# Silu on ScalarE in place of tanh and a VectorE product, in an adaptive-layernorm block

### Which function is being tuned?

```python
mod = (silu(c) @ wmod)                      # six rows per batch: sa, ca, ga, sb, cb, gb
h = layernorm(x) * (1 + ca) + sa
q, k, v = split(h @ w_qkv.T + b_qkv)        # 16 heads of 16 channels
q = softmax(q, over channels of a head) / 4
k = softmax(k, over tokens)
x = x + ga * ((q @ (k.T @ v)) @ w_proj.T + b_proj)
h = layernorm(x) * (1 + cb) + sb
gate, up = quant(h) @ quant(w_gate).T, quant(h) @ quant(w_up).T      # 704 columns each
x = x + gb * (quant(silu(gate) * up) @ quant(w_down).T)
```

### Which lines change?

ScalarE evaluates silu from PSUM, and VectorE keeps only the product with up; the first PSUM bank is released by ScalarE. The factor of two and the instruction that took it out again are gone. On ScalarE a load of silu's table stands at the start of each step. The exponential of the first query pair moves behind the third silu, next to the second pair's; its sum on VectorE and its product on GpSimd move accordingly. Every gate_tanh in the order is a gate_silu, and every h_gate is gone.

```diff
@@ ScalarE
-            def gate_tanh(b, t):
+            def gate_silu(b, t):
                 act.wait_ge(g_ps, T * b + t + 1)
-                act.activation(ffn[:, t % 2, TANH, :], gate_ps, ACT.Tanh, scale=0.5).then_inc(h_tanh, 1)
+                act.activation(ffn[:, t % 2, SILU, :], gate_ps, ACT.Silu).then_inc(h_silu, 1)
...
             def step(b):
                 m, a = b + 1, b + 2
+                act.preload_act_table(ACT.Silu)
                 q_turned(m, 1)
                 h_magnitude(b, 2)
                 h_turned(b, 1)
                 norm_1(a, 0)
-                gate_tanh(b, 3)
+                gate_silu(b, 3)
...
                 h_magnitude(b, 3)
                 k_exp(a, 1)
                 x_magnitude(m, 1)
-                gate_tanh(m, 0)
+                gate_silu(m, 0)
                 h_turned(b, 3)
                 x_high(m, 1)
                 k_tokens(a, 0)
-                q_exp(a, 0)
-                gate_tanh(m, 1)
+                gate_silu(m, 1)
                 h_magnitude(m, 0)
                 k_tokens(a, 1)
-                gate_tanh(m, 2)
+                gate_silu(m, 2)
+                q_exp(a, 0)
                 q_exp(a, 1)
@@ VectorE
-            def h_gate(b, t):
-
-                tile = ffn[:, t % 2, :, :]
-                dve.wait_ge(h_tanh, T * b + t + 1)
-                dve.scalar_tensor_tensor(tile[:, H, :], tile[:, TANH, :], 1.0, gate_ps, ALU.add, ALU.mult
-                                         ).then_inc(h_gated, 1)
-
             def h_up(b, t):
                 tile = ffn[:, t % 2, :, :]
-                dve.wait_ge(h_gated, T * b + t + 1)
+                dve.wait_ge(h_silu, T * b + t + 1)
                 dve.wait_ge(u_ps, T * b + t + 1)
-                dve.tensor_tensor(tile[:, H, :], tile[:, H, :], up_ps, ALU.mult).then_inc(h_done, 1)
+                dve.tensor_tensor(tile[:, H, :], tile[:, SILU, :], up_ps, ALU.mult).then_inc(h_done, 1)
...
-                h_gate(m, 0)
                 h_up(m, 0)
                 q_max(a, 0)
                 qv_bias(a, 2)
                 h_scales(m, 0)
-                q_sum(a, 0)
                 x_low(m, 1)
-                h_gate(m, 1)
                 qv_bias(a, 3)
                 h_round(m, 0)
                 h_up(m, 1)
                 q_max(a, 1)
                 h_scales(m, 1)
                 kv_mask(a)
-                h_gate(m, 2)
+                q_sum(a, 0)
                 q_sum(a, 1)
                 h_round(m, 1)
@@ GpSimd
                 residual(a)
-                q_norm(a, 0)
                 h_dequant(m, 0)
                 q_sub(a, 1)
                 h_scaled(m, 1)
+                q_norm(a, 0)
                 q_norm(a, 1)
@@ TensorE
             def gate_bank_one(b, t):
                 pe.wait_ge(xTl_done, 2 * b + t // 2 + 1)
                 if t > 0 or later_than(b, 0):
-                    pe.wait_ge(h_gated, T * b + t)
+                    pe.wait_ge(h_silu, T * b + t)
                 gu_piece(b, t, 0, 0, 512)
```

More of the change, by code:

```diff
@@ L132, in adaln_block @@
         ffn = sb("ffn", [P, 2, 4, F])
-        TANH, H, Y, MAG = range(4)
+        SILU, H, Y, MAG = range(4)
         hq = sb("hq", [P, 2, FP])
@@ L213, in adaln_block @@
         xT_ps, xTh_done, xTl_done = sem("xT_ps"), sem("xTh_done"), sem("xTl_done")
-        g_ps, u_ps, h_tanh, h_gated, h_done = sem("g_ps"), sem("u_ps"), sem("h_tanh"), sem("h_gated"), sem("h_done")
+        g_ps, u_ps, h_silu, h_done = sem("g_ps"), sem("u_ps"), sem("h_silu"), sem("h_done")
         h_amax, h_scale, h_inv = sem("h_amax"), sem("h_scale"), sem("h_inv")
@@ L330, in _ @@
             sp.dma_start(wd_rows[:, :, 0:F], w_down.rearrange("(r p) k -> p r k", p=P)).then_inc(down_loaded, 16)
-            sp.wait_ge(rows_made, 5)
+            sp.wait_ge(rows_made, 4)
             sp.dma_start(rows_dram, rows[:, :, :].rearrange("b r d -> b (r d)")).then_inc(rows_stored, 16)
@@ L715, in _ @@
             k_exp(1, 1)
-            gate_tanh(0, 0)
+            gate_silu(0, 0)
             x_high(0, 1)
-            gate_tanh(0, 1)
+            gate_silu(0, 1)
             k_tokens(1, 0)
@@ L727, in _ @@
             h_magnitude(0, 1)
-            gate_tanh(0, 2)
+            gate_silu(0, 2)
             q_turned(1, 0)
@@ L774, in _ @@
             norm_2(B - 1, 0)
-            gate_tanh(B - 2, 3)
+            gate_silu(B - 2, 3)
             h_turned(B - 2, 1)
@@ L782, in _ @@
             x_magnitude(B - 1, 1)
-            gate_tanh(B - 1, 0)
+            gate_silu(B - 1, 0)
             h_turned(B - 2, 3)
-            gate_tanh(B - 1, 1)
+            gate_silu(B - 1, 1)
             x_high(B - 1, 1)
             h_magnitude(B - 1, 0)
-            gate_tanh(B - 1, 2)
+            gate_silu(B - 1, 2)
             h_magnitude(B - 1, 1)
@@ L791, in _ @@
             copy_x2(B - 1)
-            gate_tanh(B - 1, 3)
+            gate_silu(B - 1, 3)
             h_magnitude(B - 1, 2)
@@ L921, in h_scales @@
                 dve.wait_ge(h_amax, T * b + t + 1)
-                dve.tensor_scalar(hscale[:, t % 2, :], hamax[:, t % 2, :], (1 + NUDGE) / 6, 2 * FLOOR,
+                dve.tensor_scalar(hscale[:, t % 2, :], hamax[:, t % 2, :], (1 + NUDGE) / 6, FLOOR,
                                   ALU.mult, ALU.max).then_inc(h_scale, 1)
@@ L1000, in modulation_rows @@
                 dve.tensor_tensor(rows[:, 1, :], rows[:, 0, :], bp_rows[:, :], ALU.mult).then_inc(rows_made, 1)
-                dve.tensor_scalar(rows[:, 4, :], rows[:, 4, :], 0.5, None, ALU.mult).then_inc(rows_made, 1)
             w_scales(0)
@@ L1048, in _ @@
             w_round(2)
-            h_gate(0, 0)
             qv_bias(1, 1)
@@ L1055, in _ @@
             x_low(0, 1)
-            h_gate(0, 1)
             qv_bias(1, 3)
@@ L1066, in _ @@
             h_round(0, 1)
-            h_gate(0, 2)
             h_up(0, 2)
@@ L1077, in step @@
                 add_residual(m, 1)
-                h_gate(b, 3)
                 down_gate(b, 0)
@@ L1128, in _ @@
             x_scales(B - 1, 0)
-            h_gate(B - 2, 3)
             x_round(B - 1, 0)
@@ L1137, in _ @@
             x_round(B - 1, 1)
-            h_gate(B - 1, 0)
             h_up(B - 1, 0)
@@ L1141, in _ @@
             down_gate(B - 2, 2)
-            h_gate(B - 1, 1)
             x_low(B - 1, 1)
@@ L1147, in _ @@
             down_gate(B - 2, 3)
-            h_gate(B - 1, 2)
             h_up(B - 1, 2)
@@ L1151, in _ @@
             h_scales(B - 1, 2)
-            h_gate(B - 1, 3)
             h_up(B - 1, 3)
```

### What did one profiled run look like?

One profiled execution on the slowest core, in us unless ns is written; L12 is line 12 of the kernel. 1 busy time (PEld: TensorE's weight loads), 2 busy tenths in 40 slices (PEclk: granted clock), 3 DMA queues, 4 the chain that ended last, 5 costly groups with the idle time before them and its releaser, 6 DMA issues.

```text
span 488.3 us, 7006 instructions
## 1 busy us (share of the span) xinstructions
PE 421.0 (86%) x2252; PEld 357.5 (73%) x2252; DVE 428.8 (88%) x714; ACT 207.1 (42%) x369; POOL 299.5 (61%) x303
## 2 busy tenths in 40 slices
PE   1968669997989989897989898998989798979966
PEld 1647447985788868796888777886879688868954
DVE  4778989989999899989999899989998999988880
ACT  2623623545424634355333633464424533433420
POOL 4427577656475855677386656586467748595461
PEclk9978969999999999999999999999999999998987
DMA  8601111000110010100110011001010010000000
GB/s 237 220 14 45 44 43 36 9 1 11 55 54 23 0 64 0 54 21 21 43 54 21 11 54 54 21 0 61 4 54 21 15 49 11 21 2 21 34 11 32
DMA packets 17180, 18.90 MB, mean 39 GB/s; under 512 B 3456, under 2 KB 15368, under 8 KB 17168
## 3 DMA queue, kind: packets, MB, share of 16 engines
q1 hardware_dynamic: 17168, 18.74, 11.9%
HBM read 14.50 MB, written 4.24 MB: 38 GB/s over the span
## 4 chain that ended last, share of the span: by engine, by line
DVE 43%; issue 19%; POOL 16%; PE 10%; ACT 6%; DMA 1%; SPq 1%; POOLq 1%; DVEq 0%; ACTq 0%
DVE ffn L930 6%; DVE hT_l L816 4%; PE ps_d L1304 3%; DVE hamax L919 3%; DVE qv L829 3%; DVE ffn L906 3%; POOL qs L393 2%; POOL ffn L417 2%; DVE ffn L913 2%; DVE hscale L922 2%; DVE ffn L933 2%; POOL ln L367 2%; DVE xT_l L899 2%; POOL hq L422 2%; DMA hq<-in_L_ffn_w_up 1%
## 5 line engine op out<-in xcount | busy, mean ns | idle before, releaser
L1174 PE MATMUL ps_gu<-wgu_h,xT_h 128*128 128x512 f32 (+3 forms) x256 | 91.2, 356 | 9.2 <-DVE ffn L913 8.3
L1304 PE MATMUL ps_d<-wd_T,hqT 128*128 128x256 f32 x384 | 92.5, 392 | 6.0 <-DVE down_g L939 6.0
L1304 PEld LDWEIGHTS ps_d<-wd_T,hqT 128*128 128x128 f32 x384 | 72.8, 196 | 17.5 <-issue 6.4
L1176 PE MATMUL ps_gu<-wgu_h,xT_l 128*128 128x512 f32 (+3 forms) x256 | 84.3, 329 | 0.0
L1175 PE MATMUL ps_gu<-wgu_l,xT_h 128*128 128x512 f32 (+3 forms) x256 | 84.2, 329 | 0.0
L417 POOL TENSOR_TENSOR ffn<-ffn,hinv 128x704 f32<-128x704 f32 x32 | 47.1, 1473 | 31.4 <-DVE hinv L925 31.4
L422 POOL TENSOR_TENSOR hq<-ffn,hscale 128x704 f32<-128x704 f32 x32 | 45.9, 1433 | 29.1 <-DVE ffn L933 29.1
L1174 PEld LDWEIGHTS ps_gu<-wgu_h,xT_h 128*128 128x128 f32 x256 | 48.6, 190 | 15.3 <-DVE ffn L913 9.4
L1175 PEld LDWEIGHTS ps_gu<-wgu_l,xT_h 128*128 128x128 f32 x256 | 48.6, 190 | 3.1
L1176 PEld LDWEIGHTS ps_gu<-wgu_h,xT_l 128*128 128x128 f32 x256 | 48.4, 189 | 2.8
L626 ACT ACTIVATE ffn<-ps_gu 128x704 f32<-128x704 f32 x32 | 24.0, 751 | 57.2 <-PE ps_gu L1176 57.2
(11 more groups left out here) (153 smaller groups left out, 988.3 us busy)
## 6 DMA issues: line engine op xcount, KB each, us to landing
x_in<-in_L_attn_x SPq DMA_DIRECT2D x8, 512.0 KB, 3.6
rep<-mod_rows SPq DMA_DIRECT2D x8, 512.0 KB, 3.7
out<-late SPq DMA_DIRECT2D x32, 128.0 KB, 1.7
late<-in_L_wmod SPq DMA_DIRECT2D x1, 1024.0 KB, 9.1
rep_gb<-mod_rows SPq DMA_DIRECT2D x8, 128.0 KB, 2.9
w_rows<-in_L_attn_w_qkv SPq DMA_DIRECT2D x1, 768.0 KB, 5.9
wd_rows<-in_L_ffn_w_down SPq DMA_DIRECT2D x1, 704.0 KB, 8.8
ffn<-in_L_ffn_w_gate SPq DMA_DIRECT2D x1, 640.0 KB, 5.0
```

The lines of the kernel that those rows point to most:

```text
L1174: pe.matmul(dst, lh, rh, start=(i == 0), stop=False)
L1176: last = pe.matmul(dst, ll, rh, start=False, stop=(i == n - 1))
L1304: last = pe.matmul(ps_d[:, 0:D], hqT[:, t % 2, c_, :], wd_T[:, c_, :], start=(c_ == 0), stop=(c_ == FC - 1))
```

### What were the times without the change?

| | |
|---|---|
| Time, median of 3 runs | 491.23 us (491.06 to 491.41) |
| Span of the profiled execution | 488.3 us |
| VectorE (DVE) busy | 428.8 us, 88% |
| TensorE (PE) busy, matmuls | 421.0 us, 86% |
| GpSimd (POOL) busy | 299.5 us, 61% |
| ScalarE (ACT) busy | 207.1 us, 42% |
| Chain that ended last, by engine | DVE 43%, issue 19%, POOL 16%, PE 10%, ACT 6% |

### What was predicted before the run?

It took VectorE to bound the kernel where the change acts, TensorE's idle 4.55 us a step capping the gain. Some 0.8 us a step, about 5 us over six steps, plus 2 us at the end made 484 us, range 472 to 495.

### What happened to the run time?

Change in run time: +0.72%.

| | before | after |
|---|---|---|
| Time, median of 11 runs each, on one chip | 490.49 us (488.60 to 491.75) | 492.97 us (492.31 to 496.49) |
| Ratio after / before | | 1.0072, 95% interval 1.0055 to 1.0088 |
| Span of the profiled execution | 488.3 us | 491.6 us |
| VectorE busy | 428.8 us, 88% | 402.0 us, 82% |
| ScalarE busy | 207.1 us, 42% | 243.7 us, 50% |

The kernel became slower by 0.7%, although VectorE lost 27 us of work.

The account below looks back on a forecast made before the run.

Parts of the forecast that it names:

- two gate products off the chain: In each loop step, the chain of waits loses two VectorE gate products, 0.81 and 0.79 us.
- a query sum moved out of the same stretch: In each loop step, moving VectorE's query sum out of the gate products' stretch frees about another us.
- VectorE's 49.6 busy us of a step: VectorE bounds the kernel where the change acts: busy 49.63 us of a 53.30 us loop step.
- 1.28 us for the load: Behind the third silu, the table load ahead of the query exponentials is exposed and adds 1.28 us a step.
- 0.62 for the exponential: Behind the third silu, one more query exponential is exposed on ScalarE and adds 0.62 us a step.
- Four in a step, three of them hidden: ScalarE gets four 1283 ns table loads a step; only the one ahead of the query exponentials was called exposed.
- 0.8 us a step off: Net of gains and costs in the loop: some 0.8 us a step, about 5 us over six steps.
- 2 us at the end: End part: five products of 0.88 us and no exponentials; half of that, 2 us, should reach the end.
- The slower way that the prediction named: Load, exponential and GpSimd product queue behind the third silu: 3.6 us against 1.6 saved, about 503 us; slower kernel 0.19.
- The 0.19 given to a slower kernel: For the whole kernel, the chance given to a result slower by over 0.2%: 0.19.

### Why was the prediction wrong?

The kernel became slower, 492.97 us against 490.49, because one table load stands on the path of every step, while the VectorE product that was taken off had cost a step next to nothing. That load is the one ahead of the query exponentials, behind the silu of a step's third feed-forward tile (the third silu below). With tanh in place of silu, and so without loads, the same order took 486.01 us and a step 53.25 us in place of 54.68: the loads cost 1.43 us a step, a load being 1.28 us long, and some 7 us in all. Moving the load ahead of the first silu out of the way changed the step by only 0.03 us. In the old order without loads, the kernel without the product had a step of 53.23 us; with it, 53.31. The product was worth 0.08 us a step. Outside the loop it was worth more: that kernel took 486.39 us against 489.97 for the kernel before beside it, and by the profiled spans its gain was 0.65 us ahead of the loop, 0.43 in five steps and 1.35 behind them.

A step cut in three, from the profiled executions (us; a step begins with its first key exponential, and the scaling of the projection is VectorE's m_scale):

| | to the third silu | from there to the scaling of the projection | rest | step |
|---|---|---|---|---|
| before | 23.60 | 5.14 | 24.58 | 53.32 |
| without product, old order, no loads | 23.54 | 5.11 | 24.58 | 53.23 |
| without product, new order, no loads | 22.79 | 5.87 | 24.60 | 53.26 |
| the change | 22.81 | 7.29 | 24.60 | 54.70 |
| the change, GpSimd's residual sum moved | 22.14 | 7.28 | 24.56 | 53.98 |

**The step that failed: the gain.** The prediction took two gate products off the chain, 0.81 and 0.79 us, and another us for a query sum moved out of the same stretch, 2.6 us in all. The third silu started only 0.79 us earlier, and next to none of that came from the product: the new order gives 0.75 us of it (23.54 to 22.79) and the product 0.06 (23.60 to 23.54). Nor did it come from the query sum: in the kernel before, moving GpSimd's first query product (the query exponential times one over its sum) alone brought the third tile's activation from 23.60 to 22.87 us. A row of the chain is the work that ended last; it does not say how close the next one is. Behind the first product stood TensorE: without it VectorE waited 0.77 us for TensorE's up columns. Behind the second stood GpSimd: the rounding that follows (VectorE's two passes over a feed-forward tile) ran beside GpSimd's residual sum (input plus bias row), took 2.83 us in its first pass in place of 2.37, and ended 0.75 us after that sum, against 0.74 in the kernel before. A third product of the step gave way to a wait of 0.63 us for the query exponential.

**The rounding beside GpSimd.** This was in the kernel before all along, and no wait shows it, since it is booked as VectorE's busy time: two passes of 2.37 and 1.63 us that take 0.88 and 0.89 us once GpSimd's work is elsewhere. The prediction began from VectorE's 49.6 busy us of a step as what bounds it. In the kernel before, with both VectorE products kept, moving GpSimd's first query product out of that stretch shortened the step from 53.31 to 52.60 us, and moving the residual too to 51.52, 478.62 us in all; VectorE's busy time of a step fell from 49.65 to 47.32 us with the same instructions. The Trainium skill says in "SBUF — State Buffer", section "SBUF: two separate sides", that of a VectorE operation with two SBUF inputs and a GpSimd operation that reads SBUF the one that starts first holds a shared port pair for the whole instruction, and the other waits. The traces agree as far as they go: a pass that began in the residual's time ended 0.74 or 0.75 us after it, whenever it had begun. The rounding also hid a part of the change's loss: with both GpSimd instructions out of its way the changed kernel's step is 53.99 us against those 51.52, 2.47 us longer in place of 1.37.

**What the new order did.** Two effects cancel. The first query product left the rounding's stretch, which brought the third silu 0.75 us forward (23.54 to 22.79), and the first exponential and its sum joined the queue behind that silu, which then took 0.76 us longer (5.11 to 5.87).

**The cost was sized a little low.** The prediction put 1.28 us for the load and 0.62 for the exponential behind the third silu. The stretch grew by 2.15 us: 1.42 by the load (5.87 to 7.29) and the rest by the order. VectorE stood still for 2.06 us ahead of the first query sum.

**The loads were placed right.** Four in a step, three of them hidden: that held, since the loads lengthened the other two stretches of the step by 0.02 us or less (22.79 to 22.81, 24.60 to 24.60). The trace has 1283 ns for every load. The Trainium skill names 1283 ns for a load in "ScalarE: Activation LUTs", section "What ACT_TABLE_LOAD costs", and adds a drain of 1380 ns for each switch. The trace agrees on the load; but it began 0.02 us after the instruction ahead of it and the exponential 0.01 us after the load, so no drain shows.

**The sum.** Forecast: 0.8 us a step off (its own terms, 2.6 less 1.9, make 0.7) and 2 us at the end, 484 us. Measured: 1.37 us a step on, and less outside the loop. By the profiled spans the key exponential of the first loop step came 0.9 us earlier, five steps added 6.8 us, and the rest took 96.0 us in place of 98.6; together 3.3 us longer. The 2 us outside the loop were thus about right, and the steps were not; that 492.97 lies within the stated 472 to 495 us owes nothing to the sum. The slower way that the prediction named, a queue of load, exponential and GpSimd product behind the third silu, is what happened in kind, by smaller amounts: 2.15 us were added where it had 3.6, and 0.79 saved where it had 1.6, so its 2.0 us a step were 1.37. The 0.19 given to a slower kernel was too little: the two sides of the sum were close, and the gain rested on rows of the chain alone.

**What the change is worth in a better order.** With silu and four loads kept and the query exponentials ahead of the third silu, where ScalarE had idled 4.8 us, the kernel took 480.28 us; with the residual moved as well, 473.20 us, 3.2% under the kernel before. Not all of that is silu's: the kernel before with the same GpSimd instructions moved took 486.13 and 478.62 us, the latter 2.2% under. That leaves some 5 to 6 us, 1.0 to 1.2%, for silu in this order, and little of it in the steps, which took 52.52 us against 52.60 and 51.30 against 51.52.

### What carries over to other kernels?

A row of the chain of waits prices nothing by itself: before counting it as a gain, look at what its successor waits for next, and whether an operation behind it is longer than the same operation elsewhere. An operation whose time varied from 0.9 to 2.8 us at one shape was here waiting while it counted as busy, and the engine it ran beside was the place to look. A table load was hidden where its engine waited anyway and cost its full length where the next result was awaited, so choose the order by idle time and not by how few swaps there are. When several things move at once, price each against a kernel that has all the other moves, or a cheap reorder is booked as the gain of the change.

### What did the runs show of the hardware that was not expected?

- VectorE's rounding pass (fp32, two SBUF inputs, 128x704) took 0.88 us alone and 2.37 to 2.94 us beside GpSimd's 2.4 us residual sum, and GpSimd's query product took 1.70 us beside it against 1.06 us elsewhere.
- Near the end the granted TensorE clock differed between executions. Windows of the kernel before (stretch, its length, busy us of PE, PEld, DVE, ACT and POOL, granted clock, DMA share and GB/s), with TensorE busy for 1.55 of 4 us ahead of the fall:

```profile
469.00:473.00 4.00, 1.55 (x8) 1.02 (x6) 3.93 (x4) 0.65 (x1) 3.12 (x2) 1.00 0.09 33
...
475.00:477.00 2.00, 1.78 (x8) 1.69 (x9) 0.00 (x0) 0.63 (x2) 0.85 (x2) 0.50 0.13 47
477.00:479.00 2.00, 2.00 (x6) 1.62 (x5) 0.00 (x0) 0.24 (x1) 0.00 (x0) 0.50 0.06 19
```

It fell to 0.50, which is 1.2 GHz. Twelve matmuls of one down product, begun at 476.56 us and for the most part at that clock, took 4.50 us and, in the next, begun at 481.64 with the clock back at 1.00 (2.4 GHz), 2.86 us. In the profiled execution of the kernel after the clock stayed at 1.00 in the last 21 us. Some of the 2.6 us by which its end part is shorter is therefore the clock; the runs don't say how much.
